# bf16 block magnitudes, values and row sums in one pass, and epsilon folded into the norm's aggregation

**Profile.** The page is one execution under the profiler, slowest core; times in us unless marked ns, Lnnn a source line. Parts: engine busy times, 40 slices in busy tenths (PEclk is TensorE's granted clock), DMA queues, the critical chain, the costliest instruction groups (busy, mean ns, idle before and its releaser), DMA issues.

```text
span 236.0 us, 4682 instructions; the slowest of 8 cores (233.6 to 236.0 us)
## 1 busy us (share of the span) xinstructions
PE 219.2 (93%) x2000; PEld 175.1 (74%) x2000; DVE 161.2 (68%) x341; ACT 70.4 (30%) x157; POOL 21.6 (9%) x38
## 2 busy tenths in 40 slices
PE   6889999999999999999789898989999999998995
PEld 5664556779986887998355767779999986874784
DVE  2457969799896889888997968442561838676211
ACT  2343446044231614452511103125114003151020
POOL 4121000000000000000000700000033300000000
PEclk9999979999999999999999999999999999999999
DMA  6999999899782000008900000160000000000000
GB/s 94 249 329 337 306 344 316 259 310 313 264 272 86 0 3 0 4 1 213 299 0 0 3 0 3 48 221 0 3 0 0 4 0 0 3 3 0 0 3 22
DMA packets 7770, 25.45 MB, mean 108 GB/s; under 512 B 1827, under 2 KB 5187, under 8 KB 6341
## 3 DMA queue, kind: packets, MB, share of 16 engines
q1 hardware_dynamic: 7750, 25.15, 34.7%
HBM read 25.02 MB, written 0.13 MB: 107 GB/s over the span
## 4 chain that ended last, share of the span: by engine, by line
PE 67%; issue 13%; DVE 10%; DMA 3%; ACT 2%; SPq 1%; POOL 1%; POOLq 0%; DVEq 0%; ACTq 0%
PE bank L278 65%; DMA w<-in_w0x 3%; DVE ng L1299 3%; SPq L1718 1%; DVE ng L1259 1%; POOL rstd L1662 1%; PE bank L300 1%; DVE h L1197 1%; DVE stats L1188 1%; ACT hT L946 1%; PE bank L532 0%; PE bank L621 0%; DVE mv L1190 0%; DVE qR L1249 0%; PE bank L443 0%
## 5 line engine op out<-in xcount | busy, mean ns | idle before, releaser
L278 PE MATMUL bank<-identb 128*128 128x512 bf16 x117 | 29.4, 380 | 0.1
L1662 POOL TENSOR_TENSOR rstd<-ve,mhalf 128x1 f32<-128x1 f32 x12 | 6.6, 549 | 180.9 <-DVE ve L1192 180.9
L278 PE MATMUL bank<-hT,w 128*128 128x128 f32 x172 | 21.1, 279 | 1.9 <-ACT hT L946 1.3
L278 PEld LDWEIGHTS bank<-hT,w 128*128 128x128 f32 x172 | 19.8, 192 | 3.2 <-issue 1.8
L278 PEld LDWEIGHTS bank<-identb 128*128 128x128 bf16 x117 | 10.8, 99 | 11.4 <-issue 0.7
L946 ACT COPY hT<-bank 128x128 f32<-128x128 f32 x22 | 5.4, 268 | 45.7 <-PE bank L300 45.4
L278 PE MATMUL bank<-ident,mxraw 128*128 128x128 f32 x88 | 17.3, 278 | 0.7 <-DVE ng L1299 0.5
L278 PE MATMUL bank<-stepw,mxw 128*128 128x128 f32 x88 | 17.0, 275 | 0.0
L278 PEld LDWEIGHTS bank<-ident,mxraw 128*128 128x128 f32 x88 | 13.7, 192 | 1.7 <-DVE mxraw L1364 0.7
L278 PE MATMUL bank<-nm,pick 128*128 128x128 f32 (+1 forms) x96 | 14.1, 289 | 0.4 <-DVE nm L1235 0.2
L1299 DVE TENSOR_REDUCE ng<-bank 128x4 f32<-128x512 f32 x16 | 9.9, 681 | 5.8 <-PE bank L278 5.8
(11 more groups left out here) (274 smaller groups left out, 436.7 us busy)
## 6 DMA issues: line engine op xcount, KB each, us to landing
w2f<-in_w2f SPq DMA_DIRECT2D x1, 4104.0 KB, 20.4
mxraw<-in_mx SPq DMA_DIRECT2D x3, 1024.0 KB, 18.9
w0f<-in_w0f SPq DMA_DIRECT2D x3, 1024.0 KB, 14.7
w<-in_t SPq DMA_DIRECT2D x3, 768.0 KB, 7.9
w<-in_w SPq DMA_DIRECT2D x1, 2048.0 KB, 28.8
w0f<-in_w2f SPq DMA_DIRECT2D x1, 2048.0 KB, 9.2
mxraw<-in_ssm SPq DMA_DIRECT2D x1, 2048.0 KB, 12.5
w<-in_w SPq DMA_DIRECT2D x4, 256.0 KB, 5.4
```

The source lines that it names most:

```text
L278: return e.matmul(out, lhsT, rhs, start=start, stop=stop, skip_group_check=True)
L1662: e.tensor_tensor(rstd[:, :], ve[:, :], mhalf[:, :], ALU.pow).then_inc(*inc("rstd", L))
```

**Timings so far.**

- median of the runs: 237.66 us (236.84 to 238.2)
- the profiled execution: 237.89 us; span of its slowest core 236.0 us
- cores: 233.6 to 236.0 us, mean granted TensorE clock 0.993 to 1.000
- TensorE busy: 219.2 us (93%)
- VectorE busy: 161.2 us (68%)
- ScalarE busy: 70.4 us (30%)
- GpSimd busy: 21.6 us (9%)
- chain that ended last: PE 67%, issue 13%, DVE 10%, DMA 3%, ACT 2%

**Reference program.**

```python
def _layernorm(x): ...                 # 12 times: (x - mean) / sqrt(var + 1e-5)

# L0 cross attention: 16 heads, 256 queries by 256 keys in feature space
softmax(scores) @ v                    # a weighted sum and a sum of the weights

# L1 feed-forward: gate, up and down, each of 256 x 1024, in an MX format
amax = max(abs(block of 32)); scale = exp2(floor(log2(amax)) - 2)
q = clip(round to the element's own exponent step) * scale
inter = silu(mx(x) @ mx(w_gate).T) * (mx(x) @ mx(w_up).T)
out = mx(inter) @ mx(w_down).T
...
```

**Patch.** Magnitudes: ScalarE takes the absolute value of the upper half of each float32 weight as bf16. Block maxima come from two folding `max` operations in bf16 and one reduction, and the elementwise lower bound is a bf16 `max`. The constant is split into two powers of two, so that the turned subtraction is two bf16 matmuls for one in float32. Weighing: each 32-column block of `v32` holds 8 values and 8 ones for each head, the results of two halves are copied out by ScalarE, and four float32 matmuls (`placed`) sort them into values and sums. Norm: `stats` gets a constant third triple.

```diff
-        step_w, step_i = sb("stepw", 128), sb("stepi", 128)
+        step_w, step_i = sb("stepw", 256, BF), sb("stepi", 256, BF)
...
                     mm(bk[:, to:to + 128], u[:, q * 128:q * 128 + 128], ident[:, :], start=q == 0)
-                    i = mm(bk[:, to:to + 128], c[:, q * 128:q * 128 + 128], step[:, :], stop=True)
+                    for part in range(2):
+                        i = mm(bk[:, to:to + 128], c[:, q * 128:q * 128 + 128], step[:, part * 128:part * 128 + 128], stop=part == 1)
...
-                    for k in parts:
-                        for c in range(2):
-                            for r in range(4):
-                                hd, cc = 4 * r + 2 * cp + c, 2 * cp + c
-                                w.wait_ge(*at("exp0", u, r))
-                                lhsT = ones32[:, cc * 32:cc * 32 + 32] if k else v32[:, (s * H + hd) * 32:(s * H + hd) * 32 + 32]
-                                i = mm(psum[3][SLOT * r:SLOT * r + 32, k * 256:k * 256 + 256], lhsT, E0[:, s, hd, :],
-                                       start=u + k + c == 0, stop=u == 3 and c == 1)
+                    bk = psum[WEIGHB[cp]] if s or 0 not in parts else take(WEIGHB[cp], "parts", cp)
+                    for c in parts:
+                        for r in range(4):
+                            hd = 4 * r + 2 * cp + c
+                            w.wait_ge(*at("exp0", u, r))
+                            i = mm(bk[SLOT * r:SLOT * r + 32, 0:256], v32[:, (s * H + hd) * 32:(s * H + hd) * 32 + 32],
+                                   E0[:, s, hd, :], start=s + c == 0, stop=s + c == 2)
...
+                def placed(n, b, *until):
+                    bk = take(b, *until)
+                    w.wait_ge(*at("place"))
+                    for k in range(2):
+                        w.wait_ge(*at("parts", k))
+                        i = mm(bk[:, 0:256], place[n][k], E[:, 256 * k:256 * k + 256], start=k == 0, stop=k == 1)
+                    i.then_inc(*inc("placed", n))
...
                 scores(2, range(4))
                 less_max(2, range(4))
+                weigh(1)
                 for rs in ((0, 1), (2, 3)):
                     scores(3, rs)
                     less_max(3, rs)
-                for u in range(1, 4):
+                for u in range(2, 4):
                     weigh(u)
+                placed(1, 7, "rec", "L0x", 3)
+                placed(0, 4, "o", "L0x")
...
+            def mx_magnitudes(n):
+                w.wait_ge(*at("load", "mxraw", n))
+                for k in range(4):
+                    e.activation(mx_mag(4 * n + k), upper(mx_raw(4 * n + k)), ACT.Abs).then_inc(*inc("mxabs", n))
...
-                e.bn_stats(stats[:, :], src).then_inc(*inc("stats", L))
+                e.bn_stats(stats[:, 0:6], src).then_inc(*inc("stats", L))
                 w.wait_ge(*at("stats", L))
+                w.wait_ge(*at("eps"))
                 e.bn_aggr(mv[:, :], stats[:, :]).then_inc(*inc("mean", L))
-                w.wait_ge(*at("mean", L))
-                e.tensor_scalar(ve[:, :], mv[:, 1:2], EPS, None, ALU.add).then_inc(*inc("var", L))
...
-                e.tensor_scalar(c.bitcast(I32), src.bitcast(I32), EXPONENT, None, ALU.bitwise_and).then_inc(*inc("mxu", *key, 0))
...
+            def mx_inter():
+                a = mxs[:, 0:32]
+                for half in range(2):
+                    gate(half, ("mxsilu", half), ("mxg", half, 1), 2 + 2 * half, 512, ("inter", half))
+                    w.wait_ge(*at("inter", half))
...
+                    e.tensor_reduce(a[:, 16 * half:16 * half + 16], blocks(uc_i[half][0]), AX, ALU.max, apply_absolute_value=True
+                                    ).then_inc(*inc("mxa", "i", 0))
+                mx_least(a, ("mxa", "i"))
+                w.wait_ge(*at("mxa", "i", 2))
+                i_above(0)
...
+                i_below(0)
+                i_top(0)
+                i_above(1)
+                mx_round(*uc_i[0], KC_I, ("i", 0))
...
+            def fold(n, level):
...
+                        e.tensor_tensor(fold1[:, 512 * half:512 * half + 512].rearrange("p (n k) -> p n k", n=32),
+                                        s3[:, :, 0:16], s3[:, :, 16:32], ALU.max).then_inc(*inc("fold", n, 0))
...
             norm_sum("L1F")
             w.wait_ge(*at("norm", "L1F"))
-            mx(h[:, :], 8, ("h",), 0, uc_h)
-            mx_out(gq[:, 0:256], *uc_h, KC_I, ("h",))
-            mx_weight(11)
...
+            mx_h()
+            mx_inter()
...
+            e.memset(stats[:, 6:8], 0.0).then_inc(*inc("eps"))
+            e.memset(stats[:, 8:9], T * 2 * EPS).then_inc(*inc("eps"))
```

More of the change, by code:

```diff
@@ L190, in build @@
         v32 = mxT[:, 2 * MXH:3 * MXH]
-        ones32 = wpT[:, 0:128]
+        place = [[wpT[:, 256 * n + 128 * k:256 * n + 128 * k + 128] for k in range(2)] for n in range(2)]
         E0 = w2f[:, 16:16 + 8192].rearrange("p (s h t) -> p s h t", s=2, h=H)
         x, h, hT = sb("x", D), sb("h", D), cut(sb("hT", D)[:, :], 2)
-        stats, mv, ve, rstd = sb("stats", 6), sb("mv", 2), sb("ve", 1), sb("rstd", 1)
+        stats, mv, rstd = sb("stats", 9), sb("mv", 2), sb("rstd", 1)
         ctok, ctxT = sb("ctok", D), cut(sb("ctxT", D)[:, :], 2)
@@ L214, in build, with mx_mag, upper @@
         mxs = sb("mxs", 64)
-        mxb = [sb(f"mxb{n}", 64) for n in range(2)]
-        mxc = [t[:, 512 * n:512 * n + 512] for t in (sb(f"mxw{n}", 1024) for n in range(2)) for n in range(2)]
-        step_w, step_i = sb("stepw", 128), sb("stepi", 128)
+        mxb = [sb(f"mxb{n}", 64) for n in range(3)]
+        mxp = [sb(f"mxp{n}", 128, BF) for n in range(3)]
+        mxm = [[t[:, 1024 * k:1024 * k + 1024] for k in range(2)] for t in (sb(f"mxm{n}", 2048, BF) for n in range(2))]
+        mxm.append([t[:, 512:1024].bitcast(BF) for t in (qT, kT)])
+        fold1, fold2 = E[:, 1024:1536].bitcast(BF), E[:, 1536:1792].bitcast(BF)
+        mip = [sb(f"mip{n}", 32, BF) for n in range(2)]
+        step_w, step_i = sb("stepw", 256, BF), sb("stepi", 256, BF)
         ctxR = cut(w1[:, 1536:1792], 2)
         gated = sb("gated", 1024)
-        KC_W, KC_I = 1.5 * 2.0 ** 22, 1.5 * 2.0 ** 20
+        KC_H, KC_W, KC_I = 1.5 * 2.0 ** 20, 2.0 ** 22 + 2.0 ** 14, 2.0 ** 20 + 2.0 ** 12
         gq = sb("gq", 1024, BF)
-        uc_h = qT[:, 512:768], kT[:, 512:768]
-        uc_i = [(gated[:, 512 * n:512 * n + 512], t[:, 512:1024]) for n, t in enumerate((qT, kT))]
+        uc_h = o[:, :], q8t[:, :]
+        uc_i = [(gated[:, 512 * n:512 * n + 512], t.bitcast(BF)) for n, t in enumerate((targets[:, :], E[:, 1664:1920]))]
         def mx_raw(i):
             return mxraw[:, 512 * i:512 * i + 512]
+        def mx_mag(i):
+            return mxm[i // 4][i % 4 // 2][:, 512 * (i % 2):512 * (i % 2) + 512]
+        def upper(ap):
+            return ap.bitcast(BF).rearrange("p (n two) -> p n two", two=2)[:, :, 1]
         gqT, hqT = cut(E[:, 1024:1536].bitcast(BF), 8), cut(E[:, 1536:1664].bitcast(BF), 2)
@@ L252, in build @@
         TURNB = (4, 2)
+        WEIGHB = (3, 5)
         MXBANK = {1: 1, 2: 1, 3: 1, 5: 5, 6: 1, 8: 6, 9: 5, 10: 6}
@@ L478, in l0x @@
                 less_max(1, (3,))
-                take(3, "o", "L0x")
                 weigh(0, (0,))
@@ L1082, in scalar_program @@
             l0x()
+            for k in range(2):
+                w.wait_ge(*at("pv0", 2 * k + 1))
+                e.copy(E[:, 256 * k:256 * k + 256], psum[WEIGHB[k]][:, 0:256]).then_inc(*inc("parts", k))
+            mx_magnitudes(1)
             w.wait_ge(*at("kz", "L1x"))
@@ L1092, in scalar_program @@
             table_ahead(0, ACT.Exp)
+            mx_magnitudes(2)
             mx_weight(2)
@@ L1125, in scalar_program @@
                 silu(E[:, half * 512:half * 512 + 512], 1 + 2 * half, 512, ("mxg", half, 0), ("mxsilu", half))
+            for half in range(2):
+                w.wait_ge(*at("inter", half))
+                e.activation(uc_i[half][1], upper(uc_i[half][0]), ACT.Abs).then_inc(*inc("iabs", half))
             table_ahead(2, ACT.Exp)
@@ L1276, in l0x @@
                 most(3, range(4))
-                mx_block_maxima(0, range(2))
+                fold(0, 0)
+                fold(0, 1)
                 max_lo0(1)
@@ L1282, in l0x_out @@
                 w.wait_ge(*at("load", "targets"))
-                w.wait_ge(*at("pv0", 3))
-                e.reciprocal(q8t[:, :], psum[3][:, 256:512]).then_inc(*inc("rec", "L0x", 3))
+                w.wait_ge(*at("placed", 1))
+                e.reciprocal(q8t[:, :], psum[7][:, 0:256]).then_inc(*inc("rec", "L0x", 3))
                 w.wait_ge(*at("rec", "L0x", 3))
@@ L1287, in l0x_out @@
                 w.wait_ge(*at("rec", "L0x", 4))
-                e.tensor_tensor(o[:, :], psum[3][:, 0:256], q8t[:, :], ALU.mult).then_inc(*inc("o", "L0x"))
+                w.wait_ge(*at("placed", 0))
+                e.tensor_tensor(o[:, :], psum[4][:, 0:256], q8t[:, :], ALU.mult).then_inc(*inc("o", "L0x"))
                 w.wait_ge(*at("o", "L0x"))
```

(205 more changed lines are left out.)

43 lines of the change are left out of this document (16 added, 27 removed).

**Estimate beforehand.** TensorE was taken to bound the stages where the change acts, 27 to 104 us, with VectorE beside it; 3.0 + 1.6 + 1.5 + 0.4 = 6.5 us gave 231.2 us, between 227.8 and 234.5.

**After the run.** Change in run time: -0.82%.

The changed kernel takes 236.65 us (median of 21 executions, 234.24 at the least), the kernel before 238.20 us in the same number; the ratio is 0.9918, with a 95% interval of 0.9895 to 0.9942. By the ratio that is faster by 2.0 us (0.8%); the two medians lie 1.55 us apart. The time is outside the stated range of 227.8 to 234.5, and the gain less than a third of the 6.5 us forecast.

A forecast was written before the change was run, and what follows sets the result against it.

The forecast's parts named there:

- The three terms of the sum: Gains forecast for the turned subtraction 3.0 us, the weighing 1.6 us and the norm 1.5 us.
- The turned subtraction: Two bf16 calls for one float32 call save about 0.11 us, 44 times; seven pieces of four calls count: 3.0 us.
- the 0.11 us saved for each float32 call replaced by two bf16 ones: Turned subtraction: float32 call 0.22 us, bf16 calls about 0.055 us each; 44 times, 4.8 us before leaving out waiting pieces.
- 0.4 us of relief: VectorE's lost maskings and float32 maxima, outside L1F, give about 0.4 us.
- The weighing: Four passes fall away, some 3.9 us, against 2.3 us for placing calls and copy: net 1.6 us.
- The cost side: Weighing: four placing calls about 0.45 us each and about 0.5 us waiting for the copy ahead: 2.3 us.
- the 3.9 us of removed passes: Weighing: a pass over 16 instructions takes about 0.9 to 1.05 us, and four fall away.
- The norm: Epsilon operation with hand-off, about 0.2 us, is exposed in eight or so of twelve norms: 1.5 us.
- L1F held at no gain: Stage L1F: first half's rounding comes behind both gates and reductions, and 15 idle matmuls, 3.40 us, stay; no gain.
- The other side: ScalarE's new operations delay copies two or three times: 7 us lost, 238.2 us; held unlikely, chance of slower 0.04.
- The strongest rival: ScalarE's four magnitudes ahead of first L0x maxima copy, fourteen operations later, delay TensorE: 7 us lost; unlikely, slower 0.04.

**Why the prediction was wrong.**

The direction was right; the size was not: 6.5 us were forecast, 3.4 us came between cores at full clock, and 2.0 us in the time of the slowest core. The main cause has two parts. The three terms of the sum (the turned subtraction, the weighing, the norm) were each taken about twice too large, which is 3.1 us. And the change made an idle stretch of TensorE in L1F longer, 2.4 us for 0.95; behind it TensorE's clock fell to 1.2 GHz on seven of eight cores, which cost another 1.2 to 1.4 us and stood nowhere in the sum.

- **The turned subtraction, forecast 3.0 us (and 0.4 us of relief).** It was not put back alone; what is left of 3.4 us after the two terms below is 1.9 us, for both. The step that failed is the 0.11 us saved for each float32 call replaced by two bf16 ones. The two bf16 calls cost 0.11 us, as forecast, but the float32 call right behind them went from 0.22 to 0.28 us: the price was read from a run of four bf16 calls in a row, and the change puts them between float32 calls. A piece of the weights went from 1.79 to 1.50 us, 0.29 less and not 0.44; seven such pieces, the number forecast, make 2.0 us, near the 1.9 left. With all float32 calls of a piece ahead of its bf16 calls a piece took 1.34 us, and the span was 0.8 us less.
- **The weighing, forecast 1.6 us.** With it alone put back the span at full clock was 0.7 us longer. The cost side was close: the four placing matmuls take 2.02 us, 0.2 us of waiting for the copy among them, and TensorE stands some 0.4 us longer around the first weighing, which now comes in two halves; 2.4 us, and 2.3 forecast. The step that failed is the 3.9 us of removed passes. On a core at full clock the eight passes took 7.3 us before, and the four that are left take 4.2, so 3.1 us went. The forecast's 0.9 to 1.05 us for a pass had a drawn length at its upper end, which overlaps the next pass (a pass drawn 1.05 us long lasts 0.86 from start to start), and the passes that stay are dearer, about 1.0 us each.
- **The norm, forecast 1.5 us.** With it alone put back the span at full clock was 0.8 us longer. The step that failed is 0.2 us for each of eight exposed norms: it is 0.10 from L2 on, and the stages L0F, L1 and L1x gained nothing. The operation and its hand-off (0.21 us) did go, but the aggregation over three triples takes 0.02 us longer, and 0.07 us came up between the power and the scaling. The removed operation isn't the whole account of a chain; the waits around it count.
- **L1F held at no gain.** Right at full clock (20.25 and 20.12 us), and for the reason given: both gates and reductions ahead of the first rounding, and 15 idle matmuls behind it. With 4 in place of the 15, and the hole ahead of them filled, the stage took 17.8 us, and the span at full clock was 227.8 and not 230.1. So 2.3 us of VectorE's saving was waiting there.
- **What the forecast left out.** It said that the first rounding comes later, and didn't follow what TensorE does meanwhile: 8 idle matmuls, then nothing for 2.4 us, where it had been 0.95. Behind that stretch the granted clock is 0.50, and the 15 idle matmuls take up to 5.09 us in place of 3.40. With ten more idle matmuls in the hole no core lowered its clock there, the mean span of a core fell from 232.2 to 230.8 us, and the median from 236.65 to 234.18 us, in four executions. The Trainium skill, "TensorE: Matmul & The Clock Gate", Part 1, says that the gate in front of the array passes half or all of the pulses by how busy the engine has lately been; both levels show here (0.50 and 1.00).
- **The other side.** The strongest rival, that ScalarE's new operations would hold up copies that TensorE needs, didn't act. Its first four magnitudes took 2.19 us in its idle 5.2 us: the copy of the first maxima started at 25.11 us on both a core before and one after. Behind them twelve operations are new, and not fourteen. So this rival was rightly given little. A rival on the clock, which is the one that acted, wasn't named.

VectorE's 13.0 us moved the end little, since it bounded few stretches. From the traces: a two-input maximum over 1024 bf16 columns takes 0.60 us from start to start, as long as a two-input operation over 512 columns of float32, while the three-input operations over 512 columns take 0.60 us with a bf16 input as without. The Trainium skill, "VectorE: DVE Perf Modes", the section on the perf-mode tier table, gives two-input operations the double rate for bf16; the trace agrees.

**What to carry to other kernels.**

Where idle matmuls stand at fixed places, every change of VectorE's order moves a hole: follow TensorE through each wait that gets longer, not only the one that gets shorter, and read the granted clock by core behind it. Price an operation among the neighbours that it will have: a cheap one between two dear ones may make these dearer. And with eight cores and the slowest counting, compare spans at equal clock first, and then the share of cores at each clock.

**What the runs showed of the hardware.**

- An idle stretch of 2.4 us in L1F was followed by a granted clock of 0.50 on seven of eight cores after the change, and by a lowered clock on three of eight in the kernel before with the same hole; with 0.95 us of idling on none of eight, and with 0.24 us on none of sixteen. The fall showed only once work had begun again: of the changed kernel's cores, core 1 resumed at 117.05 us, had a mean of 0.86 over 117 to 119 us and 0.50 over 119 to 121, so it fell some 1.4 us after resuming; core 6 showed lengthened matmuls at once (0.62 us for a pair in place of 0.49, at 119.06).
- A float32 128x128 matmul call (two instructions) takes 0.22 us from start to start behind its like and 0.28 us behind two bf16 calls of 0.055 us.
- The aggregation of norm statistics took 0.20 us over three triples and 0.18 over two.
